# Cross attention and routed experts on one core: the values of the last unit turned first, twelve tiles ranked a frame ahead, table rows made by Pool and by wide operations, the last second halves reordered

## The diff under test

Frame 8 turns the last unit's values at item 0 into two free banks, and their weighed form goes to another buffer, so that neither waits for the banks that the other stages share. VectorE ranks twelve tiles in frame 7, item 8, two tiles in frame 8, item 4, and the last two at the end, where before it ranked fourteen tiles in frame 8 and then two. The token number moves from the tile-side operand of the table matmul into the place-side operand; the tile-side operand of all 16 tiles is then one wide comparison for each of the two choices, in place of 32 small operations. Pool makes the place-side rows of the second choice for fourteen tiles. The gather table is now made ahead of the expert numbers. In the expert loop the last second halves run in another order, and the weighing of the third tile from the end is issued ahead of a split. The split of the second bias moves from frame 1 to frame 0. Buffers change places in memory so that the early ranking finds free room. Left out of the diff below: that memory order, the new semaphores, and the counts of the gate stores, which are now three.

```diff
@@ -222,12 +226,14 @@
             return 0 <= u < U
 
         A_USES = [("xT", 0), ("xT", 1), ("maxT", 0), ("xT", 2)]
-        A_USES += [(k, u + d) for u in FRAMES for k, d in (("xn2T", -2), ("outT", -1), ("attnT", -1), ("maxT", 1), ("xT", 3)) if live(u + d)]
+        A_USES += [(k, u + d) for u in FRAMES for k, d in (("xn2T", -2), ("outT", -1), ("attnT", -1), ("maxT", 1), ("xT", 3)) if live(u + d) and (k, u + d) != ("outT", U - 1)]
         Q_USES = [("q", 0), ("q", 1), ("q", 2)]
-        Q_USES += [(k, u + d) for u in FRAMES for k, d in (("logits", -2), ("outT", -1), ("wo", -1), ("q", 3)) if live(u + d)]
+        Q_USES += [(k, u + d) for u in FRAMES for k, d in (("logits", -2), ("outT", -1), ("wo", -1), ("q", 3)) if live(u + d) and (k, u + d) != ("outT", U - 1)]
         a_nth = {use: n + 1 for n, use in enumerate(A_USES)}
         q_nth = {use: n + 1 for n, use in enumerate(Q_USES)}
-        EARLY, LATE = slice(0, T - TILES_PER_UNIT), slice(T - TILES_PER_UNIT, T)
+        FIRST, NEXT, LATE = slice(0, T - 2 * TILES_PER_UNIT), slice(T - 2 * TILES_PER_UNIT, T - TILES_PER_UNIT), slice(T - TILES_PER_UNIT, T)
+        EARLY = slice(0, NEXT.stop)
+        LAST_TURN = bank[6:8]
         TAB_BANK = bank[6]
         QST_PER_USE, MAX_PER_USE = 12 * 16, 2 * 16
         KST_SP, KST_POOL = 16 * 8, 16 * 16
@@ -436,6 +442,13 @@
             second_rstd(U - 1)
 
 
+            pool.wait_ge(consts2_made, 7)
+            pool.wait_ge(places_found, 1)
+            for t in range(EARLY.start, EARLY.stop):
+                n = T + t
+                ins = nc.gpsimd.tensor_scalar(at_place[:, n, :], iota_slot[:, :], place_f[:, 1, t:t + 1], token_no[:, n:n + 1], ALU.is_equal, ALU.mult)
+            ins.then_inc(second_marked, 1)
+
             def gather(t):
                 if t >= 3:
                     pool.wait_ge(xt_filled, t - 2)
@@ -574,7 +587,7 @@
                                              ACT.Exp, scale=SCORE_SCALE).then_inc(exp_done, 1)
                     if u == 0 and i == 1:
                         weights_high(3)
-                    if u == 0 and i == 4:
+                    if u == 0 and i == 2:
                         act.wait_ge(b2_loaded, 32)
                         nc.scalar.activation(b2x[:, :, :].bitcast(F16).rearrange("p e d -> p (e d)"), b2_stage[:, :], ACT.Copy, scale=W_SCALE).then_inc(b2_high, 1)
                     if i == 0 and live(u - 1):
@@ -678,7 +691,7 @@
                 dve.wait_ge(rstd1_made, first_norm_of[v])
                 normalise(xn, x_unit(v), mv1[:, 2 * v:2 * v + 2, :], rstd1[:, 2 * v:2 * v + 2]).then_inc(ln1_done, 1)
 
-            def weigh_values(j, src):
+            def weigh_values(j, src, attn=attn):
                 values = src[:, :].rearrange("p (h c) -> p h c", c=VC)
                 step(nc.vector.reciprocal(recip[:, j, :].unsqueeze(2), values[:, :, HD:HD + 1]))
                 return nc.vector.tensor_tensor(attn[:, j, :].rearrange("p (h d) -> p h d", h=N_HEADS), values[:, :, 0:HD],
@@ -744,19 +757,20 @@
                 nc.vector.tensor_scalar(place_i[:, :, tiles], pos_i[:, :, tiles], P - 1, None, ALU.bitwise_and)
                 step(nc.vector.tensor_scalar(local_i[:, :, tiles], pos_i[:, :, tiles], 7, None, ALU.logical_shift_right))
                 nc.vector.tensor_copy(place_f[:, :, tiles], place_i[:, :, tiles])
-                step(nc.vector.tensor_copy(local_f[:, :, tiles], local_i[:, :, tiles]))
-                for j in range(TOP_K):
-                    for t in range(tiles.start, tiles.stop):
-                        nc.vector.tensor_scalar(at_place[:, j * T + t, :], iota_slot[:, :], place_f[:, j, t:t + 1], None, ALU.is_equal)
-
-            def place_in_tiles(tiles):
-
-                step(nc.vector.tensor_tensor(tile_f[:, :, tiles], local_f[:, :, tiles], base_f[:, :, tiles], ALU.add))
-                for j in range(TOP_K):
-                    for t in range(tiles.start, tiles.stop):
-                        n = j * T + t
-                        nc.vector.tensor_scalar(tab_rhs[:, n, :], iota_tile[:, :], tile_f[:, j, t:t + 1], token_no[:, n:n + 1],
-                                                ALU.is_equal, ALU.mult).then_inc(rhs_made, 1)
+                ins = nc.vector.tensor_copy(local_f[:, :, tiles], local_i[:, :, tiles])
+                if tiles is EARLY:
+                    ins.then_inc(places_found, 1)
+                    dve.wait_ge(places_found, 1)
+                else:
+                    step(ins)
+
+            def mark_tokens(j, tiles):
+
+                for t in range(tiles.start, tiles.stop):
+                    n = j * T + t
+                    ins = nc.vector.tensor_scalar(at_place[:, n, :], iota_slot[:, :], place_f[:, j, t:t + 1], token_no[:, n:n + 1],
+                                                  ALU.is_equal, ALU.mult)
+                return ins
 
             def weights_low(n):
 
@@ -834,7 +848,23 @@
                             reduce_maxima(v, n)
                     if i == 2 and u + 4 < U:
                         first_moments(u + 2)
-                    if u == 1 and i == 0:
+                    if i == 3 and live(u + 1):
+                        negate_maxima(u + 1)
+                    if i == 3 and live(u - 1):
+                        v = u - 1
+                        if v >= 1:
+                            dve.wait_ge(xn2_stored, 16 * v)
+                        if v < U - 1:
+                            dve.wait_ge(a_filled, a_nth["outT", v])
+                            weigh_values(0, A_BANK).then_inc(a_evac, 1)
+                            dve.wait_ge(q_filled, q_nth["outT", v])
+                            weigh_values(1, Q_BANK).then_inc(q_free, 1)
+                        for j in range(2 if v == U - 1 else 0):
+                            dve.wait_ge(last_turned, j + 1)
+                            weigh_values(j, LAST_TURN[j], xn).then_inc(last_weighed, 1)
+                    if i == 4 and live(u + 3):
+                        layernorm1(u + 3)
+                    if u == 0 and i == 4:
                         last = slice(B2_ROWS - 1, B2_ROWS)
                         b2_low = b2x[last, :, :].bitcast(F16).rearrange("p e d -> p (e d)")
                         step(nc.vector.memset(b2_rows[:, :], 0.0))
@@ -843,18 +873,6 @@
                         dve.wait_ge(b2_high, 1)
                         nc.vector.scalar_tensor_tensor(out=b2_low, in0=b2_stage[last, :], scalar=W_SCALE, in1=b2_low,
                                                        op0=ALU.mult, op1=ALU.subtract).then_inc(b2_made, 1)
-                    if i == 3 and live(u + 1):
-                        negate_maxima(u + 1)
-                    if i == 3 and live(u - 1):
-                        v = u - 1
-                        if v >= 1:
-                            dve.wait_ge(xn2_stored, 16 * v)
-                        dve.wait_ge(a_filled, a_nth["outT", v])
-                        weigh_values(0, A_BANK).then_inc(a_evac, 1)
-                        dve.wait_ge(q_filled, q_nth["outT", v])
-                        weigh_values(1, Q_BANK).then_inc(q_free, 1)
-                    if i == 4 and live(u + 3):
-                        layernorm1(u + 3)
                     if i == 5 and live(u - 1):
                         v = u - 1
                         dve.wait_ge(q_filled, q_nth["wo", v])
@@ -873,17 +891,23 @@
                         query_low(u + 3)
                     if i >= 1 and i - 1 in W_SLOTS[u]:
                         weights_low(SETUP_CHUNKS + w_steps.index((u, i - 1)))
+                    if u == U - 1 and i == 8:
+                        dve.wait_ge(s2_filled, ITEMS * (U - 2))
+                        dve.wait_ge(qst_landed[(U - 1) % 3], QST_PER_USE * ((U - 1) // 3 + 1))
+                        step(nc.vector.memset(ahead[:, :, :, :], 0.0))
+                        nc.vector.memset(chosen16[:, :], 0.0)
+                        dve.wait_ge(q_free, q_nth["logits", U - 3])
+                        rank_experts(FIRST)
                     if u == U and i == 4:
                         dve.wait_ge(pv_done, ITEMS * U)
-                        step(nc.vector.memset(ahead[:, :, :, :], 0.0))
-                        nc.vector.memset(chosen16[:, :], 0.0)
                         nc.vector.memset(no_add[:, :], 0.0)
                         dve.wait_ge(q_free, q_nth["logits", U - 2])
-                        rank_experts(EARLY)
+                        rank_experts(NEXT)
                     if u == U and i == 8:
                         dve.wait_ge(consts2_made, 7)
                         dve.wait_ge(ranked, 1)
                         find_places(EARLY)
+                        mark_tokens(0, EARLY).then_inc(first_marked, 1)
 
             dve.wait_ge(q_free, len(Q_USES))
             rank_experts(LATE)
@@ -893,19 +917,24 @@
             step(nc.vector.tensor_copy(n_tiles[:, :], n_int[:, :]))
```

(98 more changed lines are left out.)

## The program it belongs to

```python
x = x + tanh(g_xattn[0]) * xattn(layernorm(x), ctx, ctx, mask, Wq, bq, Wk, bk, Wv, bv, Wo, bo)
x = x + tanh(g_ffn[0]) * ffn(layernorm(x), Wg, W1, b1, W2, b2)
# x (2, 1024, 256), ctx (2, 154, 256), 16 heads of 16; 8 experts, W1 (8, 256, 1024), W2 (8, 1024, 256)

def xattn(q, k, v, kv_mask, ...):        # projections with biases, heads split
    score = einsum('bhqd,bhkd->bhqk', qh, kh) / sqrt(16)
    attn = softmax(where(kv_mask, score, -10000.0))
    return merge_heads(attn @ vh) @ Wo.T + bo

def ffn(x, Wg, W1, b1, W2, b2):          # 2048 tokens
    S = sigmoid(xt @ Wg)
    G, I = top_k(S, 2)
    h = gelu(xt @ W1[e] + b1[e]);  y = h @ W2[e] + b2[e]
    return sum over the two chosen experts e of G[e] * y[e]
```

## The kernel as it stood

| what | value |
|---|---|
| median of three runs | 500.06 us |
| the profiled execution, its own time | 498.24 us |
| its span | 496.5 us |
| TensorE matmul busy | 420.1 us (85%) |
| VectorE busy | 308.9 us (62%) |
| ScalarE busy | 219.5 us (44%) |
| Pool busy | 186.8 us (38%) |
| chain that ended last: TensorE, VectorE, DMA | 66%, 18%, 4% |

### Its profile

One profiled execution on the slowest core, in us unless ns is written; L12 is line 12 of the kernel. 1 busy time (PEld: TensorE's weight loads), 2 busy tenths in 40 slices (PEclk: granted clock), 3 DMA queues, 4 the chain that ended last, 5 costly groups with the idle time before them and its releaser, 6 DMA issues.

```text
span 496.5 us, 11071 instructions
## 1 busy us (share of the span) xinstructions
PE 420.1 (85%) x4040; PEld 324.4 (65%) x4040; DVE 308.9 (62%) x810; ACT 219.5 (44%) x553; POOL 186.8 (38%) x194
## 2 busy tenths in 40 slices
PE   5757868988989879862579999999999999999970
PEld 3523435554555445452279999999999999999960
DVE  4774787969868684588835555555555555565530
ACT  2243853655656556700044444444444444444420
POOL 8862721212222122200032545444445454444331
PEclk9885898999999999955569999999999999999995
DMA  7363443534454354302011223332222233333221
GB/s 214 84 187 103 120 150 98 174 115 135 140 146 124 97 170 134 127 0 50 0 56 34 46 45 48 51 52 50 46 44 44 47 49 50 53 47 47 24 27 17
DMA packets 35145, 40.25 MB, mean 81 GB/s; under 512 B 10431, under 2 KB 29747, under 8 KB 35091
## 3 DMA queue, kind: packets, MB, share of 16 engines
q0 software_dynamic: 12608, 27.48, 24.7%
q1 hardware_dynamic: 19953, 11.17, 8.0%
q10 hardware_dynamic: 2532, 0.89, 0.7%
HBM read 25.87 MB, written 9.50 MB: 71 GB/s over the span
## 4 chain that ended last, share of the span: by engine, by line
PE 66%; DVE 18%; issue 4%; DMA 4%; ACT 4%; ACTq 1%; POOL 1%; SPq 0%; POOLq 0%; DVEq 0%
PE bank L1242 7%; PE bank L1226 7%; PE bank L1227 7%; PE bank L1228 7%; PE bank L1243 6%; PE bank L1244 6%; PE bank L1005 6%; DVE rowmax L706 4%; PE bank L1043 3%; PE bank L1022 3%; PE bank L1152 3%; PE bank L1190 2%; PE bank L1027 2%; PE bank L1241 2%; DMA out_rows<-y_sb,scatter_tab 2%
## 5 line engine op out<-in xcount | busy, mean ns | idle before, releaser
L1226 PE MATMUL bank<-xh,W 128*128 128x128 f16 x624 | 121.7, 221 | 1.0 <-DVE xl L920 1.0
L1227 PE MATMUL bank<-xl,W 128*128 128x128 f16 x624 | 121.7, 221 | 0.0
L1228 PE MATMUL bank<-xh,W 128*128 128x128 f16 x624 | 121.7, 221 | 0.0
L631 ACT ACTIVATE h<-bank,b1T 128x128 f32<-128x128 f32 x312 | 89.1, 369 | 70.3 <-PE bank L1228 68.7
L451 POOL DMA_INDIRECT out_rows<-y_sb,scatter_tab x39 | 63.7, 1635 | 113.5 <-DVE y_sb L937 107.5
L1242 PE MATMUL bank<-W,hh 128*128 x312 | 85.5, 274 | 0.0
L1243 PE MATMUL bank<-W,hh 128*128 x312 | 85.0, 273 | 0.0
L1244 PE MATMUL bank<-W,hl 128*128 x312 | 85.0, 273 | 0.0
L928 DVE CAST hh<-h 128x512 f16<-128x512 f32 x78 | 34.1, 437 | 76.1 <-ACT h L631 76.1
L706 DVE TENSOR_REDUCE rowmax<-bank 128x2 f32<-128x308 f32 x128 | 57.2, 472 | 26.2 <-PE bank L1022 25.3
L1226 PEld LDWEIGHTS bank<-xh,W 128*128 x624 | 61.7, 99 | 4.4 <-DVE xl L920 1.4
(11 more groups left out here) (180 smaller groups left out, 671.5 us busy)
## 6 DMA issues: line engine op xcount, KB each, us to landing
W_stage<-in_L_ffn_W POOLq DMA_DIRECT2D x32, 512.0 KB, 4.2
xn_scratch<-attn SPq DMA_DIRECT2D x8, 256.0 KB, 2.2
qst<-qh SPq DMA_DIRECT2D x60, 32.0 KB, 3.0
X_late<-in_x SPq DMA_DIRECT2D x6, 256.0 KB, 7.3
out_rows<-X_late SPq DMA_DIRECT2D x6, 256.0 KB, 2.5
qst<-ql SPq DMA_DIRECT2D x28, 32.0 KB, 3.0
xg<-xn_scratch,gather_tab POOLq DMA_INDIRECT x39, 3.0
out_rows<-y_sb,scatter_tab POOLq DMA_INDIRECT x39, 3.9
```

Of the source, the lines that this page charges most:

```text
L631: ins = nc.scalar.activation(h32[s % 4][:, m * P:(m + 1) * P], H_BANKS[s % 4][:, m * P:(m + 1) * P], ACT.Gelu_apprx_tanh, scale=1.0 / W_SC ...
L1226: nc.tensor.matmul(dst, wh, xh[t % 3][:, cut], start=(c == 0), stop=False)
L1227: nc.tensor.matmul(dst, wh, xl[t % 3][:, cut], start=False, stop=False)
L1228: ins = nc.tensor.matmul(dst, wl, xh[t % 3][:, cut], start=False, stop=(c == KC - 1))
```

## Timing with the edit

Change in run time: -0.77%.

| | before | after |
|---|---|---|
| median of seven runs | 499.34 us (498.03 to 500.44) | 495.23 us (494.64 to 496.86) |
| ratio to before | | 0.9923, 95% interval 0.9905 to 0.9941 |
| the profiled execution, its own time | 498.24 us | 496.49 us |
| its span | 496.5 us | 494.7 us |

The account below looks back on a forecast made before the run. In three places an engine other than the steady matmul stream was taken to set the pace. Gains of 2 + 4.5 + 2.2 = 8.7 us led from 500.06 to 491.4 us, between 488.3 and 495.2.

Parts of the forecast that it names:

- the routing: From the last frame to the first gather: ranking, marks and right-hand rows rearranged, net 4.5 us won.
- the bias: Low half of the second bias, 2.95 us of VectorE on frame 1's chain, moved to frame 0: 2 us won.
- the end: Last three scatters: the first starts 3 us earlier, the last is then held by its own rows; 2.2 us won.
- The late residual: Last frame: ranking twelve tiles ahead of the last weighing makes the residual start near 223, about 1.8 us later.
- The wide operations: Routing: 28 small operations of 5.70 us and four more become two of about 0.75 us each, minus 5 us.
- The drain of TensorE: Routing: 32 table matmuls left nearly in one row end about 1 us behind VectorE, giving some gain back.
- Pool's part: Routing: 14 marks go from VectorE to Pool, half of 4.64 us, minus 2.3 us.
- The case against: Pool's marks over 0.8 us each, last projection held 6 us, bias blocking frame 0 like frame 1: 502.5 us.

## Looking back

### Why the prediction missed

**What made the kernel faster.** The main cause is that the table of routed tokens is made with fewer VectorE operations. The stretch from the last residual to the gather table fell from 24.74 to 19.26 us, 5.48 us; it was 24.74 us in all three profiled kernels with the old code there and 19.26 and 19.28 us in the two with the new. The largest part is the 32 small operations for the tile side, of which 28 took 5.70 us in a row and four more 0.90 us, and which are now two wide ones of 1.56 us together. That share is read from the two traces; no run undid it alone. The bias split moved out of frame 1 adds about 1.1 us: that move alone gave a ratio of 0.9978 (0.9964 to 0.9993). Against these stands a last residual that starts 2.19 us later (2.75 against another execution of the old code). So the routing won 2.7 to 3.3 us and the bias 1.1, together 3.8 to 4.4 us, and the end nothing. The kernel went from 499.34 to 495.23 us, ratio 0.9923; 491.4 us had been forecast with 495.2 as the upper bound, a gain of 8.7 us where 3.9 us came. The direction was right and the gain came out at under half: the end gave nothing of 2.2 us, the bias half of its 2 us, and the routing 1.2 to 1.8 us less than its 4.5.

**The end: the step that failed.** The prediction counted 2.2 us because the third scatter from the end no longer waits for a weighing that stands behind a split, and could start 3 us earlier. It asked what that scatter waited for and not what it would wait for next. Each scatter also waits until the one ahead has landed: before, the fourth from the end started at 471.08, and the 3.92 us that the one behind it took to land and 0.75 us to the next start give an estimate of 475.75 for the earliest start of the third, where it had been 476.70. So about 1 us was the most to be had. After the change it is the landing that holds it: its tile is weighed at 471.76 and it starts at 473.74. One scatter then took 5.00 us to land, and the stretch from the fourth-last weighing to the last scatter went from 15.54 to 15.82 us. With the new order as the only change to the kernel before, the kernel took 499.25 us where the kernel before took 499.27, ratio 0.9995 (0.9981 to 1.001): nothing was won. The Trainium skill, "DMA: Bandwidth & Descriptors", rules for kernel authors, says that an accumulating DMA has to wait for an earlier one's semaphore when it may touch the same bytes, since nothing holds them between its read and its write; both experts of a token add into its row, and the kernel has that wait between all its scatters. No run here took it away.

**The bias: mis-sized.** 2 us were counted and about 1.1 us came. The assumption that frame 0 absorbs the operation because no row maxima are due in that item was too kind. It stands on the chain of waits there as a whole (2.28 us, with the weight operation of 1.23 us behind it), and the row maxima behind it start at 63.1 and not at 60.4. The net gain says that a part of these 2.7 us is given back later; where was not traced.

**The routing: mis-sized in its terms, 4.5 us counted and 2.7 to 3.3 us found.** The late residual was foreseen with its mechanism, that the ranking put ahead of the last weighing holds the output projection; it was priced at 1.8 us and is 2.19 to 2.75 us. The wide operations were priced at about 0.75 us each and took 0.78. The drain of TensorE, priced at 1 us against the gain, cost nothing: the 32 table matmuls ran in two bursts of 0.63 and 0.76 us and VectorE was still busy with the tile bounds when they ended. The gather table, now made ahead of the expert numbers, follows the tile bounds by 0.03 us and not 0.64; the prediction did not count these 0.61 us. Both went the kernel's way by luck and hid part of the miss.

What the sum had too high is Pool's part: minus 2.3 us for half the marks. A mark now also multiplies by the token number and takes 0.229 us on VectorE where it took 0.166, so 4.64 us became 3.21 and not 2.32. And Pool's fourteen marks take 12.59 us, 0.90 us each, and slow what VectorE does beside them: the fourteen comparisons of the last ranking take 1.46 us with Pool at work and 1.22 without, the scan 0.39 and 0.17. With all marks on VectorE that stretch took 20.94 us where it takes 19.26: Pool takes 3.12 us of work over and costs 1.44 us in the work beside it, 1.68 us net.

The Trainium skill, "SBUF — State Buffer", two separate sides, says that VectorE and GpSimd (Pool) share a pair of ports as an exclusive lock, which a VectorE operation needs in a two-port mode, or with two inputs in SBUF while the GpSimd operation reads SBUF. The slowed comparisons and the scan, which have two inputs, agree with it. But the two wide operations have two as well and took 1.56 us with Pool at work and without, so here the rule does not sort them all. A masking of four integers, with one input, took 0.39 us beside Pool and 0.17 us without; whether it ran in a two-port mode no trace here shows. The Trainium skill, "GPSIMD Engine Reference", engine selection, puts elementwise operations of two inputs there at about twice VectorE's time and those of one input at roughly line rate. A mark has one tensor input and two scalars per partition, and takes 0.90 us there against 0.23 us on VectorE, four times; the measurement decides.

**The case against.** The prediction's worst case had Pool's marks at over 0.8 us each, the projection held by the ranking's full 6 us, and the bias operation blocking frame 0 as it had frame 1. The first came (0.90 us), the second did not (2.19 to 2.75 us), and the third came in part, since the move still won about 1.1 us.

**What the early ranking did.** The prediction took the later residual as the price of filling idle time. It is the largest single loss in the change. With the twelve tiles ranked behind the last weighing, as the fourteen had been, and all else as changed, the kernel took 491.71 us, ratio 0.9859 (0.9834 to 0.9885) where the change as made has 0.9923 (0.9905 to 0.9941). The trace shows 2.46 us of it: the values stood turned in their banks at 211.4, VectorE ranked until 215.5 and weighed from 216.67, and TensorE was idle for 4.48 us before it could turn the weighed values at 218.15. Behind the weighing the same ranking runs beside the 3.65 us of the projection and costs only its own time. In that order the values turned first let the weighing start 1.5 to 1.9 us sooner, but ranking in two pieces takes VectorE 1.75 us more up to the residual, and that stretch, 17.17 us, is no shorter than the 16.88 to 17.44 us of the old code. The rest of the difference in the medians, some 1 us, is not explained. The two profiled executions differ also in the setup (1.70 us), in the expert part (0.98 us, with the clock) and in the last scatters (1.20 us), and none of these is shown to come from the ranking.

### What to carry to other kernels

Before a wait is credited with its whole length, write down the second-latest event that the same instruction waits for; in the row of DMAs here it was the landing of the one before. Before work is pulled forward into idle time on the engine of the critical path, look which short operation behind it the other engines wait for, and put the work behind that one: here 6.4 us of ranking ahead of 1.3 us of weighing cost 2.46 us. An operation given to Pool is priced by its own time there and by what VectorE loses beside it.

### What the runs showed of the hardware that was not expected

The moment at which TensorE's clock rises at the start of the experts differs from run to run, and the time follows it. The windows of one microsecond, before and then after (each row has its length, the busy time of PE, PEld (TensorE's weight load), DVE, ACT and POOL, the granted clock, the DMA share and GB/s):

```profile
254.00:255.00 1.00, 1.00 (x11) 1.00 (x10) 0.38 (x2) 0.78 (x2) 0.00 (x0) 0.50 0.16 63
255.00:256.00 1.00, 1.00 (x14) 1.00 (x12) 0.19 (x2) 0.99 (x2) 0.46 (x1) 0.60 0.00 0
256.00:257.00 1.00, 1.00 (x22) 1.00 (x20) 0.00 (x0) 1.00 (x5) 0.49 (x1) 1.00 0.00 0
```

```profile
253.00:254.00 1.00, 1.00 (x13) 1.00 (x11) 0.00 (x0) 0.99 (x5) 0.88 (x1) 0.50 0.00 0
254.00:255.00 1.00, 1.00 (x15) 1.00 (x14) 0.65 (x2) 0.63 (x4) 0.06 (x1) 0.70 0.29 59
255.00:256.00 1.00, 1.00 (x20) 0.99 (x17) 0.65 (x2) 0.85 (x5) 0.00 (x0) 1.00 0.20 76
```

A granted clock of 0.50 is 1.2 GHz and 1.00 is 2.4 GHz; if the clock rises once in a microsecond, a mean of 0.60 means full speed in its last fifth. Before, the first layer's first matmul is at 251.64 and the clock rises near 255.8, 4.2 us later; after, they are at 248.88 and near 254.6, 5.7 us. From that first matmul to the fourth-last weighing it is 218.68 and 219.43 us, 0.75 us more; 1.5 us longer at half speed come to the same 0.75 us, so in the profiled pair the later rise takes back about that much. Over all six profiled kernels the rise came 2.8 to 5.7 us after the first matmul, and that stretch took 218.45 to 219.43 us in the same order (the two with the earliest rise both 218.45). In all of them the windows show TensorE busy without a pause from that first matmul to the rise. What sets the moment was not settled.

The second of the last four scatters landed after 5.00, 5.05 and 5.20 us in three of the four kernels with the new order (after; the order alone; all marks on VectorE) and after 3.72 us in the fourth (ranking behind the weighing), where the stretch from the fourth-last weighing to the last scatter took 14.62 us and so 0.9 us less than before, about the 1 us that is the most to be had. In the two kernels with the old order the last scatters landed in 3.67 to 3.92 us. In the new order that scatter is issued while VectorE splits a tile: its subtraction of 0.69 us starts at 473.65 in the kernel after, and the scatter at 473.74. But the fast one has the same neighbour (468.57 and 468.44), so this is no more than a suspicion.
